# First attention layer of a graph network: the weights of self loop and edges from one difference and two rectifications, with a new timetable for the layer

**Profiler page.** The page is one execution under the profiler, slowest core; times in us unless marked ns, Lnnn a source line. Parts: engine busy times, 40 slices in busy tenths (PEclk is TensorE's granted clock), DMA queues, the critical chain, the costliest instruction groups (busy, mean ns, idle before and its releaser), DMA issues.

```text
span 6260.3 us, 83369 instructions
## 1 busy us (share of the span) xinstructions
PE 5316.3 (85%) x14969; PEld 2394.6 (38%) x14969; DVE 4608.3 (74%) x7024; ACT 3716.1 (59%) x6506; POOL 4795.5 (77%) x3808
## 2 busy tenths in 40 slices
PE   3899898886998788888898886888888898788887
PEld 2444444443444333333333332333333343333333
DVE  2666666665676788888888866888888444388886
ACT  1888888886565234443444433444444777688886
POOL 4888888878887888888888828888884788877767
PEclk9999999998999899999999998999999999899999
DMA  2777777778875222222222205555553899965553
GB/s 52 180 185 188 189 189 185 186 181 136 150 149 123 56 47 52 50 50 49 52 49 47 45 17 140 149 154 150 154 152 100 200 217 214 213 130 110 117 117 66
DMA packets 1006547, 780.71 MB, mean 125 GB/s; under 512 B 708339, under 2 KB 913967, under 8 KB 1006394
## 3 DMA queue, kind: packets, MB, share of 16 engines
q1 hardware_dynamic: 816794, 618.16, 41.2%
q0 software_dynamic: 189600, 161.13, 13.4%
HBM read 424.22 MB, written 354.40 MB: 124 GB/s over the span
## 4 chain that ended last, share of the span: by engine, by line
PE 39%; SPq 18%; DVE 15%; issue 13%; ACT 9%; POOL 4%; DMA 2%; DVEq 1%; ACTq 0%; POOLq 0%
PE PA L876 22%; PE PB L876 14%; SPq L474 10%; ACT SQ L1143 5%; SPq L459 3%; SPq L462 3%; DVE XD L1418 2%; DVE Y L1418 2%; DVE H L1418 1%; POOL TILE L723 1%; POOL MAPV L739 1%; DVE MX L1418 1%; DVE H L1444 1%; DMA UN<-MB 1%; PE PA L961 1%
## 5 line engine op out<-in xcount | busy, mean ns | idle before, releaser
L723 POOL DMA_INDIRECT TILE<-T,MAPV x800 | 1112.1, 1390 | 362.3 <-issue 357.8
L1143 ACT ACTIVATE SQ<-SQ 128x500 f32<-128x500 f32 (+2 forms) x1800 | 1096.0, 617 | 206.2 <-DVE SQ L1487 161.6
L1143 ACT ACTIVATE SQ<-PA,VEC 128x500 f32<-128x500 f32 x950 | 638.7, 672 | 474.8 <-PE PA L876 356.8
L842 POOL DMA_INDIRECT out<-ROWS,SCATI x400 | 532.6, 1332 | 207.6 <-issue 118.1
L876 PE MATMUL PA<-SQ,AVG 128*128 128x500 f32 x1200 | 645.9, 626 | 22.9 <-ACT SQ L1143 20.6
L739 POOL DMA_INDIRECT BIG<-T,MAPV x400 | 496.6, 1241 | 202.8 <-issue 202.8
L739 POOL DMA_INDIRECT BIG<-x,DSTI x400 | 503.7, 1259 | 183.2 <-issue 121.3
L739 POOL DMA_INDIRECT MAPV<-MAP,SRCI x400 | 520.9, 1302 | 123.6 <-issue 121.0
L739 POOL DMA_INDIRECT BIG<-x,SRCI x400 | 504.4, 1261 | 121.9 <-issue 121.9
L770 POOL DMA_INDIRECT MAP<-MAPV,SCATI x400 | 498.1, 1245 | 121.9 <-issue 115.2
L1143 ACT ACTIVATE SQ<-PB,VEC 128x500 f32<-128x500 f32 x750 | 499.3, 668 | 104.1 <-PE PB L876 103.7
(11 more groups left out here) (293 smaller groups left out, 11870.9 us busy)
## 6 DMA issues: line engine op xcount, KB each, us to landing
T<-ROWS SPq DMA_DIRECT2D x150, 448.0 KB
MA<-MASKS SPq DMA_DIRECT2D x400, 125.0 KB
T<-ROWS SPq DMA_DIRECT2D x300, 112.0 KB
XD<-xT SPq DMA_DIRECT2D x200, 125.0 KB
XG<-BIG POOLq DMA_DIRECT2D x50, 500.0 KB
XN<-H SPq DMA_DIRECT2D x200, 125.0 KB
UN<-MB SPq DMA_DIRECT2D x200, 125.0 KB
MB<-MASKS SPq DMA_DIRECT2D x200, 125.0 KB
```

Source lines behind the costliest of these rows:

```text
L723: g.indirect_dma_start(tile[l][0:TE, c:c + cols], None, table, bass.IndirectOffsetOnAxis(index(q * J2 + h * J + j), 0)).then_inc(P.got[l], 16)
L842: g.indirect_dma_start(out, bass.IndirectOffsetOnAxis(SCATC(q * J2 + h * J + j), 0), ROWS[l][0:TE, c:c + D], None, bounds_check=N - 1, oob ...
L1143: a.activation(o(l), in_(l), f, **kw).then_inc(P.s[l], 1)
```

**Old kernel.**

| | us |
|---|---|
| time before, median of 3 runs | 6271.75 (6260.62 to 6277.76) |
| the profiled execution's own time | 6262.08 |
| its span | 6260.3 |
| PE busy over the span | 5316.3 (85%) |
| VectorE (DVE) | 4608.3 (74%) |
| ScalarE (ACT) | 3716.1 (59%) |
| GpSimd (POOL) | 4795.5 (77%) |

**Computes.**

```python
alpha = a_src_n[src2] + a_dst_n[dst2] + a_edge          # edges, then one self loop for each node
alpha = jnp.where(alpha >= 0, alpha, 0.2 * alpha)
amax = jax.ops.segment_max(alpha, dst2, num_segments=n)
ae = jnp.exp(alpha - amax[dst2])
denom = jax.ops.segment_sum(ae, dst2, num_segments=n)
attn = ae / denom[dst2]
msg = xw[src2] * attn[:, :, None]
agg = jax.ops.segment_sum(msg, dst2, num_segments=n)
h = x + jax.nn.elu(agg.reshape(n, H * C) @ Wp + bp)     # then a layer norm, a residual and another norm
```

**Change tried.** Before, VectorE forms max(m, s), then m - max and s - max side by side in `RW` (three operations), and ScalarE takes one exponential of both halves. After, VectorE forms d = m - s alone, ScalarE writes relu(d) and relu(-d) side by side into `RW`, and its exponential of both halves has scale -1. The number of stages stays 78: the names `mfin`, `g1`, `g2` become `gd`, `gr0`, `gr1`, and both rectifications wait for the same stage. The lengths of all stages of the layer and the lanes' offsets are replaced.

```diff
-    "l1": ((0, 139, 278, 417),
-           (12, 1, 13, 7, 17, 5, 4, 9, 1, 4, 1, 15, 6, 2, 3, 11, 4, 1, 1, 1, 27, 2, 10, 11, 8, 5,
-            14, 2, 23, 9, 4, 3, 1, 8, 1, 10, 5, 8, 2, 11, 4, 4, 5, 10, 20, 3, 14, 17, 5, 6, 7, 2,
-            13, 1, 1, 1, 1, 15, 17, 3, 6, 9, 10, 21, 20, 10, 1, 2, 5, 2, 1, 6, 5, 5, 14, 6, 2, 1)),
+    "l1": ((0, 138, 277, 415),
+           (1, 3, 7, 17, 21, 3, 1, 9, 8, 1, 1, 5, 5, 9, 1, 2, 4, 1, 17, 5, 20, 1, 18, 2, 8, 9, 1, 5,
+            10, 19, 3, 2, 3, 7, 7, 6, 13, 8, 7, 10, 1, 12, 1, 1, 24, 3, 8, 8, 1, 18, 1, 5, 4, 2, 17,
+            1, 20, 1, 12, 1, 5, 10, 17, 13, 20, 1, 9, 1, 1, 1, 9, 1, 6, 2, 1, 20, 3, 14)),
...
-                   "esum", "lcnt", "rcnt", "emean", "sself", "sadd", "sleaky", "mfin", "g1", "g2", "gexp",
+                   "esum", "lcnt", "rcnt", "emean", "sself", "sadd", "sleaky", "gd", "gr0", "gr1", "gexp",
...
-            def on(buf, rows=128):
-                return lambda l: buf[l][0:rows, 0:W]
+            def on(buf, rows=128, c0=0):
+                return lambda l: buf[l][0:rows, c0:c0 + W]
...
-                yield from each(P, i, l, "g2", lambda l: RW[l][0:HR, :], lambda l: RW[l][0:HR, :], ACT.Exp)
+                yield from each(P, i, l, "gd", on(RW, HR, W), on(RW, HR), ACT.Relu)
+                yield from each(P, i, l, "gd", on(RW, HR), on(RW, HR), ACT.Relu, scale=-1.0)
+                yield from each(P, i, l, "gr1", lambda l: RW[l][0:HR, :], lambda l: RW[l][0:HR, :], ACT.Exp, scale=-1.0)
...
-                yield from tt(P, i, l, "sleaky", on(Y, n), on(MX, n), on(SQ, n), ALU.max)
-                yield from tt(P, i, l, "mfin", on(RW, n), on(MX, n), on(Y, n), ALU.subtract)
-                yield from tt(P, i, l, "g1", on(RW, n, W), on(SQ, n), on(Y, n), ALU.subtract)
+                yield from tt(P, i, l, "sleaky", on(RW, n), on(MX, n), on(SQ, n), ALU.subtract)
```

**Outcome.** The kernel needs nearly the same time, 0.33% less.

The changed kernel takes 6251.01 us (median of 11 runs, 6238.16 to 6257.36); the kernel before takes 6271.75 us (11 runs, 6260.62 to 6277.76). The ratio is 0.9967, with a 95% interval of 0.9959 to 0.9976: 20.7 us or 0.33% less, where 68 us of VectorE's work was taken away.

The account below looks back on a forecast made before the run. The prediction took GpSimd's gathers as the limit: some 12 us to win before they set the pace, plus a possible 5 to 10 us from shorter gathers, only partly used, so 10 us off: 6262 us, range 6240 to 6282 us.

Parts of the forecast that it names:

- That busy VectorE and TensorE are not the whole answer: In this layer TensorE (358.13 us) and VectorE (354.40 us of 400) look like the bound, but GpSimd is full.
- The cap of 0.25 us for a pair, 12 us in all: In this layer the other engines can win only this much before GpSimd's gathers, 32.90 us for a pair, set the pace.
- The bonus of 5 to 10 us: On GpSimd, two VectorE operations less for a pair may shorten the gathers, returning 0.1 to 0.2 us for a pair.
- the 10 us that I took for the whole: Total gain forecast for the kernel, giving 6262 us, since the new timetable may use only part of the possible gain.
- faster by over 0.3%: Outcome for the whole kernel: time falls by more than 0.3%; chance 0.25.
- the favoured one: Outcome for the whole kernel: time stays within 0.3%; chance 0.61.
- The 1.353 us that I took for a gather: Average length of a GpSimd gather, used where less VectorE work might shorten the gathers.
- The way to the other side: The new order of stages leaves TensorE waiting 0.7 us more for each pair: 6305 us; chance of slower 0.14.
- the chain of a pair keeps its length: In this layer the chain of a pair keeps its four steps, so its length hardly changes.

**Why the prediction was right, and what it mis-sized.**

**The main cause.** The gain is small because GpSimd's gathers cap it. It issues 20 gathers for every pair (a block of edges; the layer has 50) with no pause but 0.30 us between two, about 33 us in all, and the kernel before already took 33.15 us for a pair. With three of the 20 gathers left out the changed kernel took 6180.17 us, 84.3 us less than the kernel before, while the same omission in the kernel before brought 5.4 us, which its measurement doesn't tell from nothing. So the change frees about 79 us on the other engines (84.3 less 5.4), and with all the gathers 20.7 us of them were seen. What went on VectorE is only part of that: the new timetable alone, in the kernel before with three gathers left out, took 58.6 us less.

**That busy VectorE and TensorE are not the whole answer** was the first step: both were busy for about 356 us of 400 and looked like the bound, and 68 us of VectorE went. Right. GpSimd at 325 us looked less busy, yet its 0.30 us ahead of each of 258 instructions filled the rest; the count of the idle times showed it. The chain that ended last went through TensorE before (60% of the stretch in two of its lines) and goes through GpSimd's gathers now (68%).

**The cap of 0.25 us for a pair, 12 us in all**, from the difference of two rates (33.15 us for TensorE's transposes of the gathered rows, 32.90 us for the gathers). Right in kind: after the change the two rates were 33.10 and 33.08 us, and from 2100 to 3700 us 38 transposes waited for a gather, 55.1 us in all, against 3 and 4.9 us before.

**The bonus of 5 to 10 us, if less work on VectorE lets the gathers run quicker, and the 10 us that I took for the whole because the new timetable might use only part.** Here is the mis-sized term: 20.7 us measured, about the cap and the bonus together, while the prediction let the new timetable waste half of it. By the medians it wastes nothing: the new operations in the old order took 19.8 us less, and with the new order 20.7. The gain of 0.33% (interval 0.24% to 0.41%) lies just inside the outcome "faster by over 0.3%", to which I gave 0.25, and not in the favoured one; the interval reaches into both. The 1.353 us that I took for a gather was the mean of the `TILE` gathers alone; all 20 averaged 1.31 us. With the new operations in the old order the gathers ran at 32.74 us for a pair, against 32.88 us before over the same 34 pairs; 0.14 us times 50 is 7 us, a bonus of the size forecast, though there the gathers do not set the pace. In the profiled execution of the changed kernel they ran at 33.04 us and there was no bonus; that execution was the slowest of 11. At which rate they ran in its quicker executions isn't in any trace, so how the 20.7 us divide between cap and bonus in the changed kernel itself stays open.

**A term that the prediction does not have is TensorE's clock.** In the stretch of 400 us its granted clock was 0.99 on average before (2.4 GHz, with short pieces at 1.2 GHz: 0.66 from 2650 to 2655 us, 1.00 on both sides of it) and 1.00 after. One hundredth of the 358.13 us that TensorE was busy is 3.6 us, or 0.3 us for a pair: by this estimate, and if TensorE sets the pace throughout, the clock could make up a part of the 20.7 us, but little of the 84.3 us. Whether it is a cause or goes with the other order of waits, no run separates.

**The way to the other side**, an order of stages that leaves TensorE waiting 0.7 us more for a pair (put at 6305 us; 50 times 0.7 us on 6271.75 us is 6307), did not come about. The new timetable in the kernel before, with its three operations, changed nothing that can be told from noise (ratio 0.9995, 0.9986 to 1.0004), but with the three gathers left out as well it took 6201.96 us, 58.6 us less. It is the better order, and the gathers hide that.

**That the chain of a pair keeps its length** was right for the operations themselves: one subtraction of 0.680 us, two rectifications of 0.611 us and the exponential of 1.034 us make 2.94 us, against 3.05 us for the three operations before (0.653, 0.680 and 0.679 us) and the exponential. The rectifications are on ScalarE, which is busy for less than half of the stretch. No run tests what that length is worth.

The new operations reach the same gain by two roads. In the old order the kernel runs at a pace of its own, 32.78 us for a pair with and without the gathers. In the new order it could run at 31.59 us and is held at about 33 by the gathers. The two ceilings lie about 0.3 us apart. Whether that is chance isn't shown: how long a gather lasts depends on what VectorE does beside it, and in the old order the gathers kept step with the transposes (32.74 and 32.78 us for a pair) though neither waited for the other. Without the runs with fewer gathers the new timetable would look worthless.

**What to carry to other kernels.**

Before crediting work taken off a busy engine, take the rate of every engine that the layer feeds on, from start to start over many rounds, and subtract: the gain ends near where the next rate begins. An engine that is never idle for longer than its issue gap is full, whatever its busy share says. But full does not mean that it sets the pace: GpSimd was as full in the kernel before, and in the changed kernel with three gathers left out, where it merely ran ahead (28.58 us for a pair, the transposes 31.59). Only the rates tell, and the waits of the engine that it feeds. A change that seems to bring nothing may be hidden under such a ceiling, and the test is to thin out the ceiling's work in both kernels and compare.

**What the runs showed of the hardware.**

A gather's instruction on GpSimd takes 1.20 us, or up to 1.96 us (2.11 us in the changed kernel), and what VectorE does at its start goes with the difference. In the kernel before (GpSimd, then VectorE, from the timelines):

```profile
2829.31 1.20 POOL L739 DMA_INDIRECT MAPV<-MAP,SRCI  x1 [0.30 <-issue]
2830.81 1.69 POOL L739 DMA_INDIRECT MAPV<-MAP,SRCI  x1 [0.30 <-issue]
```

```profile
2829.27 1.26 DVE L1418 TENSOR_TENSOR_SCAN XD<-MA,CAR,PB 64x500 f32<-64x500 f32 x1
...
2830.75 0.68 DVE L1444 TENSOR_TENSOR RW<-MX,Y 101x500 f32<-101x500 f32 x1
```

The first gather starts while a scan reads one of its two inputs from PSUM, and takes 1.20 us. The second starts while an operation reads both from SBUF, one of the two that the change removes: it ends at 2832.50, 1.07 us after that operation's end. From 2240 to 3500 us 190 of 767 gathers took over 1.3 us in the kernel before and 197 of 762 in the changed one, and in every one of them VectorE was, 0.1 us after the gather's start, in an operation whose inputs are all in SBUF; in nine cases of ten or more the gather ended 1.0 to 1.1 us after that operation. Beside operations with an input in PSUM the mean excess over 1.20 us was at most 0.014 us. Not every gather beside an operation on SBUF alone was long. This is read from the traces; no run here changes such operands alone.

The Trainium skill, in "SBUF — State Buffer", section "Who interferes with whom", says that a VectorE instruction with two SBUF inputs contends with a GpSimd instruction that reads SBUF. The trace agrees, if the gather's instruction is one that reads SBUF, which no run here shows. The same section of the Trainium skill says that a probe did not show `tensor_tensor` stalling a DMA. The instructions of the indirect DMAs here differ: the one above takes 1.69 us beside one instead of 1.20.

The stretch adds 2.2 us to a pair before (20 gathers, 0.11 us each above 1.20 us) and 2.4 us in the changed kernel's trace, although such operations then fill 12.5 us of a pair instead of 13.8. So their amount alone does not set it; where the gathers fall between them probably does. That may be why single executions of the changed kernel spread over 19 us, from 6238.16 to 6257.36; neither is shown.
